# Four conditional layers on one core: Gram-Schmidt moved to Gram matrices, a PSUM half for each token half, float32 score tiles

## What was changed

The program is rewritten on the same arithmetic. What is computed for the output stays; these parts are made in another way:

- **Gram-Schmidt** works on the two 32x32 Gram matrices, made once by PE, and on the coefficient matrix beside them (`gw`, 64 partitions by 64 columns and a copy of the current row). A step is one shuffle, reciprocal, scale and three small multiply-adds on DVE and two instructions on POOL; PE and ACT take no part. At the end the coefficients are transposed and multiplied with U and V (`gs_vectors`).
- **PSUM**: each half has four banks of its own (`bank[t][k]`); the waits for the other half go.
- **Sums** are accumulated by PE: x and the L0 biases, the L1 residual, the attention residual and the response bias enter a bank as transposes or as a product with the identity (`y0_x`, `y1_a`, `x1_a`, `resp_bias`), and statistics read the bank.
- **Normalising** is done by ACT (`apply`: scale rstd, bias -mean*rstd, four instructions of 128x128), except L1's, whose scale and shift DVE applies at once (`centred`, `affine1`). DVE makes the bias (`shift`).
- **Scores**: q is masked to one head at a time in float32 and multiplied in 32x32 tiles of the array, two row groups in turn (`scores(t, pair)`); no float16 parts.
- **Expert weights** are picked by 128 matmuls of 8 columns, already in place for the product; 20 DVE copies go.
- **keep_warm** is left only at the start, 8 matmuls.
- **Loads**: SP issues ten, ACT five; the token-major x and three bias rows are no longer loaded. 

The diff covers nearly every line; this is its core:

```diff
-            def gs_step(i):
-                if i == 0:
-                    pe.wait_ge(ld["gs"], 16)
-                else:
-                    pe.wait_ge(s["gs_col"], i)
...
+            def gram_first():
+                pe.wait_ge(ld["gs"], 16)
+                for k in range(2):
+                    half = uv[:, k * R:(k + 1) * R]
+                    i = mm(gram[k * R:(k + 1) * R, 0:R], half, half, start=True, stop=True)
+                i.then_inc(s["gram_pre"], 1)
...
+            def gs_root_step(i):
+                pool.wait_ge(s["gs_row"], i + 1)
+                tt(gsn[:, i:i + 1], gw[:, GW:GW + 1], half_pos[:], ALU.pow)\
+                    .then_inc(s["gs_n"], 1)
+                pool.wait_ge(s["gs_n"], i + 1)
+                tt(gsne[:, i:i + 1], gsn[:, i:i + 1], bigeps[:, i:i + 1], ALU.add)\
+                    .then_inc(s["gs_ne"], 1)
...
+            def gs_row_step(i):
+                v.stream_shuffle(gw[:, GW:GW + R + 1], gw[:, i:i + R + 1], [i] * 32)\
+                    .then_inc(s["gs_row"], 1)
+            def gs_scale_step(i):
+                dve.wait_ge(s["gs_ne"], i + 1)
+                v.reciprocal(gsr[:, c], gsne[:, c]).then_inc(s["gs_r"], 1)
+                dve.wait_ge(s["gs_r"], i + 1)
+                v.tensor_scalar(gse[:, 2 * i:2 * i + 2], view(gw, i, [(GW - i, 2)], rows=2 * R),
+                                gsr[:, c], gsr[:, c], ALU.mult, ALU.mult)\
...
+                v.scalar_tensor_tensor(gsk[:, c], gse[:, 2 * i + 1:2 * i + 2], 2.0,
+                                       gse[:, 2 * i:2 * i + 1], ALU.subtract, ALU.mult)\
...
+            def gs_update_step(i):
+                v.scalar_tensor_tensor(gw[:, R:R + i + 1], gw[:, GW + R - i:GW + R + 1],
+                                       gse[:, 2 * i:2 * i + 1], gw[:, R:R + i + 1], ALU.mult,
+                                       ALU.subtract, reverse1=True).then_inc(s["gs_w"], 1)
...
+                    v.scalar_tensor_tensor(gw[:, i + 1:R], gw[:, GW + 1:GW + R - i], gsk[:, c],
+                                           gw[:, i + 1:R], ALU.mult, ALU.add)\
+                        .then_inc(s["gs_g"], 1)
...
+            def scores(t, pair):
+                for r in pair:
+                    pe.wait_ge(s[("hF_ready", "q_ready", "k_ready", "v_ready")[r]], t + 1)
+                    mm(bank[t][SCORE_BANK[r]][:], identb[:], view(maskr, 0, [(0, HB), (1, S)]),
+                       start=True, stop=False, skip_group_check=True)
+                pe.wait_ge(s["k_ready"], t + 1)
+                for h in (0, 2, 1, 3):
+                    pe.wait_ge(s["qm_dve" if h < 2 else "qm_act"], 2 * t + h % 2 + 1)
+                    for b in range(HB):
+                        sl = slice(b * S, (b + 1) * S)
+                        for r in pair:
+                            rows_ = slice(r * A, (r + 1) * A)
+                            i = mm(bank[t][SCORE_BANK[r]][h * S:(h + 1) * S, sl],
+                                   qm[t][rows_, h * HT + b * S:h * HT + (b + 1) * S],
+                                   k32[t][rows_, sl], start=False, stop=(b == HB - 1),
+                                   skip_group_check=True)
...
+            def pick_experts():
+                for o in range(A):
+                    for c in range(Q):
+                        mm(picked[c * A:(c + 1) * A, o * 8:(o + 1) * 8],
+                           expw[:, o * A:(o + 1) * A], view(onehot, c * Q, [(HB, NT), (1, Q)],
+                                                            rows=EX), start=True, stop=True)
...
+            def apply(i, t):
+                source = (bank[t][1], None, a1T[t], bank[t][0])[i]
+                for c in range(Q):
+                    sl = slice(c * P, (c + 1) * P)
+                    nc.scalar.activation(n[t][:, sl], source[:, sl], ACT.Identity,
+                                         bias=nb[i][t][:, c:c + 1], scale=rstd[i][t][:, c:c + 1])\
+                        .then_inc(ln[i]["n"], 1)
...
+            def x1_a(t):
+                pe.wait_ge(s[f"ex_ready{t}"], Q)
+                pe.wait_ge(s["a1bo_ready"], t + 1)
+                mm(bank[t][0][:], ident[:], a1bo[t][:], start=True, stop=False,
+                   skip_group_check=True)
```

More of the change, by code:

```diff
@@ L44 @@
 HD = A + Q
+GW = 2 * R
 EPS = 1e-5
@@ new lines, in down, with expert @@
+            def down(t):
+                pe.wait_ge(ld["w1"], 16)
+                pe.wait_ge(s["aF_ready"], t + 1)
+                if t == 0:
+                    pe.wait_ge(s["expT_ready"], 1)
+                for c in range(Q):
+                    i = mm(bank[t][3][c * A:(c + 1) * A, 0:P], w1[:, 0:A],
+                           aF[t][:, c * P:(c + 1) * P], start=True, stop=True)
+                i.then_inc(s["hid_pre"], 1)
+            def expert(t):
+                pe.wait_ge(s["expT_ready"], 1)
+                pe.wait_ge(s["hid_ready"], t + 1)
+                for j in range(Q):
+                    for c in range(Q):
+                        i = mm(bank[t][3][c * A:(c + 1) * A, P + j * S:P + (j + 1) * S],
+                               view(expT, t * Q + j, [(8, A)], c * A, A),
+                               hid[t][c * A:(c + 1) * A, j * S:(j + 1) * S],
+                               start=True, stop=True)
+                i.then_inc(s["hid2_pre"], 1)
@@ L418, in values @@
-            def values(t, *free):
-                after(free)
+                mm(bank[t][3][:], w2[:, P:2 * P], hF[t][:], start=True, stop=True)\
+                    .then_inc(s["k_pre"], 1)
+            def values(t):
                 pe.wait_ge(ld["w2"], 16)
@@ L585, in _, with gs_vectors @@
-            gs()
-            scores(0, 0, ("hid_ready", 2))
-            keep_warm(S_[2], 5, ("h_ready", 7))
-            gs()
-            scores(0, 1, ("hid2_ready", 2))
-            scores(0, 2, ("h_ready", 7))
-            gs()
+            def gs_vectors():
+                pe.wait_ge(ld["eye"], 16)
+                pe.wait_ge(s["gs_fin"], 6)
+                pe.wait_ge(s["o_ready"], Q)
+                for k in range(2):
+                    half = slice(k * R, (k + 1) * R)
+                    i = mm(fin[half, 0:P], gwT[half, :], uvT[half, :], start=True, stop=True)
+                i.then_inc(s["gs_uv_pre"], 1)
@@ new lines, in _ @@
+            pre(0, 'nr')
+            pre(1, 'nr')
+            y0_x(0)
+            y0_branch(0, 'nr')
+            y0_branch(0, 'tsr')
+            y0_branch(0, 'sr')
+            pre(1, 'sr0')
+            y0_x(1)
+            y0_branch(1, 'tsr')
+            z(1)
+            aT(0)
+            y0_branch(1, 'nr')
+            y0_branch(1, 'sr')
+            down(0)
+            y1_a(0)
+            expert(0)
+            y1_up(0)
+            aT(1)
+            down(1)
+            expert(1)
@@ L592, in _ @@
+            y1_a(1)
+            y1_up(1)
+            hT(0)
+            keys(0)
+            queries(0)
+            values(0)
+            scores(0, (0, 1))
+            scores(0, (2, 3))
+            hT(1)
             subtract(0, 0)
-            scores(0, 3, ("v_ready", 1))
-            to_F("h", 1, ("hF_ready", 1))
-            gs()
             subtract(0, 1)
             subtract(0, 2)
+            queries(1)
+            keys(1)
+            values(1)
             subtract(0, 3)
-            queries(1, ("q_ready", 1))
@@ L600, in _ @@
[L600 to L607 removed]
+            context(0, 0)
+            scores(1, (0, 1))
+            scores(1, (2, 3))
+            x1_a(0)
+            subtract(1, 0)
             context(0, 1)
@@ new lines, in _ @@
+            load(eye_pack[:], "eye")
+            act.wait_ge(s["filler_ready"], 1)
+            nc.scalar.activation(warm[:], filler[:, 0:1], ACT.Gelu)
+            modulation()
+            pre_gelu(0, 'sr0')
+            pre_gelu(0, 'tsr')
+            pre_gelu(0, 'sr1')
+            pre_gelu(1, 'sr1')
+            z_gelu(0)
+            evac_experts()
+            pre_gelu(1, 'tsr')
+            pre_gelu(0, 'nr')
+            pre_gelu(1, 'nr')
+            pre_gelu(1, 'sr0')
+            apply(0, 0)
```

1516 lines of the change are left out of this document (706 added, 810 removed).

## The program it belongs to

```python
# L0: one of three branches by itok_B_0_2, then residual and LayerNorm
out_nr  = gelu(x @ w1_nr + b1_nr) @ w2_nr + b2_nr
out_tsr = gelu(x @ w1_tsr + b1_tsr) @ w2_tsr + b2_tsr
out_sr  = gelu(gelu(x @ w1_sr + b1_sr) @ w2_sr + b2_sr) @ w3_sr + b3_sr
x = layernorm(x + where(c == 0, out_nr, where(c == 1, out_tsr, out_sr)))
# L1: adapter with one of 16 expert matrices (32x32) for each sequence
h = gelu(x @ down_W.T + down_b)
x = layernorm((h @ expert_W[idx].T + expert_b[idx] + domain_emb[idx]) @ up_W.T + up_b + x)
# L2: transformer block, 16 heads of 8 features, causal, 32 tokens a sequence
h = layernorm(x); q, k, v = h @ Wq + bq, h @ Wk + bk, h @ Wv + bv
x1 = x + softmax(mask(q k^T / sqrt(8))) v @ Wo + bo
x = x + g * (x1 + gelu(layernorm(x1) @ W1 + b1) @ W2 + b2 - x)
# L3: low-rank response; U and V are 128x32
U_o, V_o = gram_schmidt(U), gram_schmidt(V); basis = U_o @ V_o.T
strength = sigmoid(relu(mean(x) @ gate_w1.T + gate_b1) @ gate_w2.T + gate_b2) * sigmoid(safety)
x = x + strength * ((x @ basis) @ basis.T[:, :32] @ resp_w.T + resp_b + safety_bias)

def gram_schmidt(X):                      # 32 columns, one after the other
    for i in range(32):
        q = X[:, i] / (norm(X[:, i]) + 1e-8)
        X[:, i] = q
        X[:, i+1:] -= outer(q, q @ X[:, i+1:])
    return X
```

## The kernel as it stood

| what | value |
|---|---|
| median of three executions | 157.5 us |
| span of the profiled execution, first to last instruction | 155.5 us |
| PE, DVE, ACT, POOL busy | 131.8, 82.7, 56.2, 78.5 us |
| mean granted PE clock | 0.80 of full |
| PE instructions (matmul records) | 1448 |
| HBM read, written | 3.77 MB, 0.52 MB |

### Profiler output for the unedited kernel

The page is one execution under the profiler, slowest core; times in us unless marked ns, Lnnn a source line. Parts: engine busy times, 40 slices in busy tenths (PEclk is TensorE's granted clock), DMA queues, the critical chain, the costliest instruction groups (busy, mean ns, idle before and its releaser), DMA issues.

```text
span 155.5 us, 3723 instructions
## 1 busy us (share of the span) xinstructions
PE 131.8 (85%) x1448; PEld 77.0 (50%) x1448; DVE 82.7 (53%) x306; ACT 56.2 (36%) x130; POOL 78.5 (51%) x168
## 2 busy tenths in 40 slices
PE   6799999998867497499999397999979987898970
PEld 2235754376424132355644175576344933667960
DVE  0510244943688755866765935377564374427413
ACT  8992051123113005820556700232128426311210
POOL 0345257533689947867633725449555974300000
PEclk9999996599999659955558955555899999999555
DMA  4894000000000000000000000000000000000102
GB/s 151 271 361 189 0 4 0 2 0 0 2 0 4 0 0 0 6 0 6 0 4 0 4 4 4 0 0 4 4 0 0 0 4 0 4 0 0 67 0 67
DMA packets 2252, 4.53 MB, mean 29 GB/s; under 512 B 411, under 2 KB 923, under 8 KB 2235
## 3 DMA queue, kind: packets, MB, share of 16 engines
q1 hardware_dynamic: 2235, 4.30, 8.1%
HBM read 3.77 MB, written 0.52 MB: 28 GB/s over the span
## 4 chain that ended last, share of the span: by engine, by line
PE 59%; POOL 16%; DVE 9%; issue 5%; ACT 4%; DMA 2%; SPq 2%; POOLq 0%; DVEq 0%
PE G L286 7%; PE S L311 5%; POOL gsr L891 4%; POOL gsn L885 4%; PE B L331 4%; PE S L276 3%; PE B L371 3%; PE S L453 2%; PE S L444 2%; PE S L446 2%; PE S L445 2%; PE B L347 2%; PE B L345 2%; POOL gsne L888 2%; PE S L435 2%
## 5 line engine op out<-in xcount | busy, mean ns | idle before, releaser
L885 POOL TENSOR_TENSOR gsn<-gsn,half_pos 64x1 f32<-64x1 f32 x32 | 18.7, 584 | 37.3 <-ACT gsq L683 37.3
L683 ACT ACTIVATE gsq<-G 64x128 f32<-64x128 f32 x32 | 8.6, 270 | 55.6 <-PE G L286 55.5
L1041 DVE SCALAR_TENSOR_TENSOR gs_pack<-G,gsf,gs_pack 64x128 f32<-64x128 f32 x32 | 10.9, 341 | 25.5 <-POOL gsf L895 25.3
L286 PE MATMUL G<-gs_pack 32*32 32x128 f32 x128 | 15.6, 327 | 8.5 <-DVE gs_pack L1041 7.3
L1035 DVE CUSTOM_DVE_ANT_0 gsjunk<-gs_pack,G 64x128 f32<-64x128 f32 x32 | 10.8, 336 | 21.1 <-ACT gsq L683 21.1
L891 POOL TENSOR_TENSOR gsr<-gsne,minus_two 64x1 f32<-64x1 f32 x32 | 18.3, 572 | 2.7
L286 PEld LDWEIGHTS G<-gs_pack 32*32 32x32 f32 x128 | 5.0, 115 | 24.6 <-DVE gs_pack L1041 18.3
L444 PE MATMUL S<-kh,qbh 32*128 32x32 f16 x128 | 11.4, 185 | 2.5 <-DVE qbl L1162 2.5
L444 PEld LDWEIGHTS S<-kh,qbh 32*128 32x128 f16 x128 | 10.5, 99 | 2.9 <-DVE qbl L1162 2.8
L445 PEld LDWEIGHTS S<-kl,qbh 32*128 32x128 f16 x128 | 10.7, 101 | 1.7 <-issue 1.7
L276 PE MATMUL S<-filler 128*128 128x512 bf16 x26 | 10.1, 546 | 1.2 <-DVE filler L1078 1.2
(11 more groups left out here) (153 smaller groups left out, 269.7 us busy)
## 6 DMA issues: line engine op xcount, KB each, us to landing
rows<-in_rows SPq DMA_DIRECT2D x1, 576.0 KB, 6.8
xT<-in_xT SPq DMA_DIRECT2D x1, 512.0 KB, 5.3
w<-in_w SPq DMA_DIRECT2D x1, 512.0 KB, 7.6
w<-in_w0b SPq DMA_DIRECT2D x1, 320.0 KB, 3.0
w<-in_w SPq DMA_DIRECT2D x1, 288.0 KB, 5.8
w<-in_w0a SPq DMA_DIRECT2D x1, 256.0 KB, 2.7
xF<-in_xFa SPq DMA_DIRECT2D x1, 256.0 KB, 2.9
xF<-in_xFb SPq DMA_DIRECT2D x1, 256.0 KB, 4.4
```

What stands on the lines that cost most here:

```text
L286: j = mm(G[half, 0:P], view(ident, k * R + i, [(0, R)], k * R, R), uv[half, :], start=True, stop=True)
L885: nc.gpsimd.tensor_tensor(gsn[:, i:i + 1], gsn2[:, i:i + 1], half_pos[:], ALU.pow)\
L1041: v.scalar_tensor_tensor(uv[:], G[0:2 * R, 0:P], gsf[:, i:i + 1], uv[:], ALU.mult, ALU.add).then_inc(s["gs_col"], 1)
```

## On the chip

New time over old: 0.931, so faster.

The changed kernel took 147.1 us (median of four executions, 145.0 to 147.6), the kernel before 159.6 in the same session. The ratio is 0.931, with a 95% interval from 0.917 to 0.945: 5 to 8% faster. The forecast was 141 us with a range from 125 to 156. Executions of one kernel fall into a fast and a slow group; every ratio here is of the fast ones alone, by which the gain is 10.5 us and not 12.5, while times are medians of all, and differences between kernels agree by either to within 1.5 us unless two numbers are given.

What follows compares the result with a forecast made beforehand. PE was taken to bound L0 and the scores, latency from Gram-Schmidt L1 and the end. The stages 4.4 + 23.0 + 23.5 + 42.2 + 13.0 + 20.5 + 12.5 make 139.1, plus 2.0: 141 us, range 125 to 156.

Steps and rivals of the forecast that it cites:

- L0, 23.0 us: First layer, up to 27.4 us: all of it on PE at full clock, 23.0 us (was 33.4).
- its term for picking: In L0: 136 tiny expert-picking products, 272 records, cost 2.8 us; 4.7 at half clock.
- L1 and Gram-Schmidt: L1 until first score: 23.5 us, hand-overs 1.4 and one Gram-Schmidt piece 0.9 included; a Gram-Schmidt step 2.1, 67 for all.
- The rival of steps and layers that still wait: DVE's 32 waits for POOL stay unhidden, Gram-Schmidt steps and layers delay each other: 152 us, chance 17%.
- Scores, 42.2 us: Scores and context: PE's list, 47.8 us at half clock, comes to 42.2 (was 44.5).
- The overlap of row groups: In the scores: two row groups with the same columns run side by side, a pair costing 0.118 or 0.069 us.
- the rival "in turn": In the scores: row-group pairs with the same columns don't overlap, each costs 0.236 us: 168 us, slower, chance 10%.
- 18% of full clock: In the score block: the old stage's share of time at full clock is kept, taking 47.8 us to 42.2.
- the forecast's own signs of being wrong: PE standing idle in the score block, or DVE's longest waits being for POOL's root.
- the rival at 126 us: Scores run at full clock, the block takes 27.5 us instead of 42.2: 126 us, chance 13%.
- Hand-over and feed-forward: From scores through feed-forward: 13.0 us and 20.5 us, together 33.5 (was 28.2), with 2.0 until the clock has risen.
- The end: Last stage, gating, readouts, response and store: 12.5 us (was 15.7).

Runs made afterwards that it cites:

- A quarter of the picking: The changed kernel with three quarters of the expert picking left out (32 of 128 products issued): 138.5 us, ratio 0.884.
- the wide picking: The changed kernel with four wide products and three DVE block transposes in place of 136 tiny picking products and one ACT copy: 139.0 us, ratio 0.878.
- the short version: The changed kernel with the last 24 of the 32 Gram-Schmidt steps left out on DVE and POOL: 144.0 us.
- the rotated scores with fillers: The changed kernel with score products rotating through eight tiles, plus 4 matmuls on zeros after every 64 of them: 142.8 us, ratio 0.906.

## Afterwards

### Why the prediction was right, and where it was wrong

The kernel became faster, as forecast, and its time lies inside the range, 6 us above the forecast. By steps:

- **L0, 23.0 us, is the step that failed**, in its term for picking: "272 records in four column tiles ... I take 2.8, since dense products surround it". The price of a record was right (193 in 1.78 us, 9 ns). What was missing is the supply of instructions: the 128-record rows never showed more than one fetch's worth on end. The gap made it 5.4, and behind it stood 10 us at half clock that the sum had at full. A quarter of the picking and the wide picking both give 8 us of the kernel's time back, 5.7 and 5.2 of it in L0. The remaining 2.6 to 3.1 us of the stage's 8.3 are another error: in these two kernels L0 has the clock at 1.0 and still ends at 30.0 and 30.5, not at 27.4. PE waits 1.3 and 1.0 us there for ACT's normalising, where the sum had all of L0 on PE; the rest stays open.
- **L1 and Gram-Schmidt.** The step of 2.1 us was met (2.09 from one shuffle to the next at 118.8), and Gram-Schmidt stayed off the path but for 3 to 5 us. The stage took 2.5 us less than its terms with their allowances for hand-overs and for a piece in the way. The rival of steps and layers that still wait falls with the short version (3 to 5 us, not 12). Its sign came close, though: DVE's waits for POOL's root add up to 13.3 us, its second longest, in pieces of at most 0.9.
- **Scores, 42.2 us.** The overlap of row groups, read off one pair of rows, held; the rival "in turn" gives 161.9 when it is made to happen, where I had 168. But 18% of full clock was counted as a gain, and for the score products it isn't one: 128 records ran in 2.08 us at full clock and then PE waited 1.65. The block was 2.5 us longer, and PE stood idle in it for 4.1 us, 3.9 of it "issue" in the score calls, which is one of the forecast's own signs of being wrong. For the same reason the rival at 126 us is unlikely to have come: at full clock the fetches still set 3.7 us for 128 records, an estimated 30 us for the 1024, as much as the forecast had at half clock.
- **Hand-over and feed-forward** were overestimated by 2.3 and 2.0: the allowance for a rising clock and for waits wasn't needed in full.
- **The end** was 2.7 us longer; the clock was 0.5 from 135.6 to 142.4:

```profile
132.10 1.05 PE L521 MATMUL P<-col,h 32*128 32x1 f32 x8
...
136.70 1.86 PE L521 MATMUL P<-col,h 32*128 32x1 f32 x8
138.50 3.78 PE L538 MATMUL P<-m,oF 128*128 128x128 f32 x16
```

The same gate product costs 1.05 for one half and 1.86 for the other, and the response products 3.78 where twice the 1.16 us of eight at full clock in the earlier trace rows is 2.3: together 2.3 of the 2.7 us, by estimate. Nothing was tried against that. (The terms of the score block and of the end add up to 47.9 and 12.6 where the forecast writes 47.8 and 12.5; nothing hangs on it.)

That the span came out 7 us off and not 13 is luck: the misses of 8.3, 2.5 and 2.7 us were offset by 6.8 us of allowances that weren't needed. The direction was right in part for another reason than the sum's. The sum put 10.4 of its 16.4 us of gain into L0 (33.4 to 23.0), where 2.1 came; it named Gram-Schmidt as the source of latency, but not that its steps took PE's time in the score block, and it credited that block with 2.3 us without pricing the old products, so that it couldn't say that the score tiles work against the gain.

### What to carry to other kernels

Count instructions, not only columns: in these kernels a piece of some 131 PE records came every 3.7 us, 28 ns a record, so a longer run of shorter records went at the pace of the fetches. Another tile order and work put in between changed little there (143.8, 142.8 and 139.1 us), and full clock nothing; fewer, wider products gave 8 us in L0. Price the work that a change removes from its own rows as carefully as the work that it adds, or a dear replacement hides in an old stage's length. When a rewrite changes many things, cut the suspected one short in both versions: that told here in two runs which part the gain came from.

### What the runs showed of the hardware

- PE's instructions come in pieces of 16 KB, 123 to 133 matmul records. In the score calls a new fetch started every 3.4 to 4.3 us, though its transfer took 0.9 to 1.5 us in the trace. Why it takes that long stays open.
- A float32 product of 32x32 leaves records every 49 ns at half clock when neighbours share the tile (256 in 12.55 us), 25 in pairs of row groups (231 in 5.85), 12 with eight tiles in rotation (128 in 1.53).
- A pause of some 2 us in a dense list stood ahead of a fall of the clock to 0.5 in L0, once for a fetch and once for DVE; two other falls there had no such pause ahead, and in the rotated scores with fillers the clock was 0.5 from 56.9 to 74.0 with PE busy for 16.8 of 17.1 us. What makes the clock fall stays open.
